# Expert weights reloaded in pieces, closer attention-only windows, casts moved to the first stage

### What does this kernel compute?

```python
xn = layernorm(x)
# attention
q, k, v = (xn @ W.T + b for W, b in ((Wq, bq), (Wk, bk), (Wv, bv)))   # split in 16 heads
probs = softmax(where(causal, q @ k.T / sqrt(128), -inf))
attn = (probs @ v) @ Wo.T + bo
# experts
logits = xn @ router_w + router_b
topk_vals, topk_idx = top_k(logits, 2)
full_w = scatter(softmax(topk_vals), topk_idx)                         # [tokens, 8]
h = einsum('td,edf->etf', xn, expert_w) + expert_b[:, None, :]
combined = einsum('etf,te->tf', silu(h), full_w)
y = xn + combined @ proj_w + proj_b
ffn = norm_w * y / sqrt(mean(y * y) + 1e-6)
return x + attn + ffn
```

### What was edited?

The windows become shorter (64, 74, 74, 74, 40 in place of 70, 135, 135, 135, 40). Each row block of `W` is loaded in pieces: `LAST[e]` is the first tile at which no later tile can need expert e, and the next phase's weights of expert e are loaded from that tile on, e = 0 after tile 16, e = 1 after 32, then 34, 35, 36, 37 and 38; those of expert 7 (`LATE`) are loaded in the first tiles of the phase that uses them, and waited for at its tile 16. The casts to `po` run in the first stage. The reload of `po` into `W` now waits also until the first rows of y are gathered (`d_y`), and the first load of `cat` is issued before it, into a place that was `qt0` and `kt0`. The bias rows are loaded a phase ahead.

```diff
@@ -58,7 +58,11 @@
 NSTEP = NH * NT
 PHASES = NC4
 MOE_MM = ND + 1
-WINDOWS = (70.0, 135.0, 135.0, 135.0, 40.0)
+
+
+LAST = [min((e + 1) * NT, (2 * S + 127 * (e + 1)) // 128) for e in range(E)]
+LATE = E - 1
+WINDOWS = (64.0, 74.0, 74.0, 74.0, 40.0)
 
 
 def step_weight(i):
@@ -255,8 +259,8 @@
 
 
     es_e = ExitStack()
+    cat = sb("cat_s", [128, NH * 256], BF16, es_e)
     yb = [sb(f"yb{i}", [128, D], F32, es_e) for i in range(2)]
-    cat = sb("cat_s", [128, NH * 256], BF16, es_e)
     cT = sb("cT", [128, D], BF16, es_e)
     xb = [sb(f"xb{i}", [128, D], F32, es_e) for i in range(2)]
     nwb = sb("nwb", [128, D], BF16, es_e)
@@ -283,6 +287,7 @@
     d_xgr = [sem(f"d_xgr{i}") for i in range(4)]
     d_po, d_pw, d_wo = sem("d_po"), sem("d_pw"), sem("d_wo")
     d_W = [sem(f"d_W{j}") for j in range(ND)]
+    d_late = sem("d_late")
     d_q = [sem(f"d_q{i}") for i in range(2)]
     d_k = [sem(f"d_k{i}") for i in range(2)]
     d_v = [sem(f"d_v{i}") for i in range(2)]
@@ -403,6 +408,10 @@
             q.wait_ge(v_y, m + 1)
             q.dma_start(out=dy[s * 128:(s + 1) * 128, c * 512:(c + 1) * 512], in_=ys[m % 3][:]
                         ).then_inc(s_y[m % 3], 16)
+
+        def cat_load(b):
+            q.dma_start(out=three(cat.ap(), 256),
+                        in_=dcat[:, :, b * 256:(b + 1) * 256].rearrange("h d t -> d h t")).then_inc(d_cat, 16)
 
         for m in range(3):
             xg_load(m)
@@ -422,21 +431,22 @@
             if g == DONE[NM - 1][0]:
                 y_store(NM - 1)
 
+                q.wait_ge(p_s, UBASE[(NH - 1) * NT])
+                q.wait_ge(p_pv, (NH - 1) * 8)
+                q.wait_ge(s_ot[0], 16 * ((NH - 1) * 4 + 1))
+                cat_load(0)
+
                 q.wait_ge(d_po, 16 * 16)
+                q.wait_ge(d_y, 32)
                 for j in range(ND):
-                    q.wait_ge(p_w, PHASES * ND - ND + j + 1)
+                    q.wait_ge(p_w, j + 1)
                     q.dma_start(out=W[j][:], in_=dpo[j]).then_inc(d_pw if j < 8 else d_wo, 16)
-
-        def cat_load(b):
-            q.dma_start(out=three(cat.ap(), 256),
-                        in_=dcat[:, :, b * 256:(b + 1) * 256].rearrange("h d t -> d h t")).then_inc(d_cat, 16)
 
         def x_load(t):
             q.dma_start(out=xb[t % 2][:], in_=dx[t * 128:(t + 1) * 128, :]).then_inc(d_xb[t % 2], 16)
 
         q.wait_ge(s_ot[0], 16 * NH * 4)
         q.wait_ge(s_ot[1], 16 * NH * 4)
-        cat_load(0)
         x_load(0)
         x_load(1)
         for t in range(NT):
@@ -459,9 +469,14 @@
             of = dwv[n] if n < NC4 else dwqk[n - NC4]
             q.dma_start(out=wr[n % 3][:], in_=of, max_dma_last_dim=2048).then_inc(d_wr[n % 3], 16)
 
-        def experts(k):
-
-            q.dma_start(out=W[k % ND][:], in_=dew[k], max_dma_last_dim=2048).then_inc(d_W[k % ND], 16)
+        def experts(k, lo, hi, to):
+
+            q.dma_start(out=W[k % ND][:, lo * 512:hi * 512], in_=dew[k, :, lo * 512:hi * 512],
+                        max_dma_last_dim=2048 if hi - lo == E else 512 * (hi - lo)).then_inc(to, 16)
+
+        def cast_piece(k, group):
+            q.wait_ge(p_g, group)
+            q.dma_start(out=dpo[k], in_=dpw[k] if k < 8 else dwo[k - 8], max_dma_last_dim=2048).then_inc(d_po, 16)
 
         def gather(s):
             if s >= 4:
@@ -480,7 +495,12 @@
         q.wait_ge(a_xn, 14)
         weights(2)
         weights(3)
+
+        for k in range(5):
+            cast_piece(k, 19 + 3 * k)
         weights(4)
+        for k in range(5, 10):
+            cast_piece(k, 20 + 3 * k)
         weights(5)
         for r in range(3):
             q.wait_ge(s_xn[r], 16 * ((NT + 2 - r) // 3))
@@ -489,13 +509,20 @@
         for k in range(8):
             for s in range(5 * k, min(5 * k + 5, NS)):
                 gather(s)
+                if s < 4:
+                    cast_piece(10 + s, 51 + 4 * s)
+            if k == 0:
+                cast_piece(14, 69)
+                cast_piece(15, 73)
             if 6 + k < 12:
                 weights(6 + k)
 
-            experts(8 + k)
+            experts(8 + k, 0, E, d_W[8 + k])
         q.wait_ge(p_g, NG)
         for j in range(8):
-            experts(j)
+            experts(j, 0, LATE, d_W[j])
+        for j in range(8):
+            experts(j, LATE, E, d_late)
 
 
         for r in range(4):
@@ -505,18 +532,28 @@
         for b in range(2):
             q.memset(ebs[b][:], 0.0)
         q.drain()
+        def bias_rows(c):
+            q.dma_start(out=ebs[c % 2][0:E, :], in_=deb[:, c * 512:(c + 1) * 512]).then_inc(d_eb[c % 2], 16)
+
+        bias_rows(0)
+        bias_rows(1)
         for c in range(NC4):
-            if c >= 2:
-                q.wait_ge(p_moe, (c - 1) * NS)
-            q.dma_start(out=ebs[c % 2][0:E, :], in_=deb[:, c * 512:(c + 1) * 512]).then_inc(d_eb[c % 2], 16)
             if c:
+
                 for j in range(ND):
-                    q.wait_ge(p_w, (c - 1) * ND + j + 1)
-                    experts(c * ND + j)
-
-            for k in range(4 * c, 4 * c + 4):
-                q.wait_ge(p_moe, c * NS + 2 + 8 * (k % 4))
-                q.dma_start(out=dpo[k], in_=dpw[k] if k < 8 else dwo[k - 8], max_dma_last_dim=2048).then_inc(d_po, 16)
+                    q.wait_ge(p_moe, c * NS + j // 2)
+                    if j == 0 and c + 1 < NC4:
+                        bias_rows(c + 1)
+                    experts(c * ND + j, LATE, E, d_late)
+            if c + 1 < NC4:
+
+                for j in range(ND):
+                    q.wait_ge(p_moe, c * NS + LAST[0] + j)
+                    experts((c + 1) * ND + j, 0, 1, d_W[j])
+                for e in range(1, LATE):
+                    q.wait_ge(p_moe, c * NS + LAST[e])
+                    for j in range(ND):
+                        experts((c + 1) * ND + j, e, e + 1, d_W[j])
 
         for r in range(3):
             q.wait_ge(s_y[r], 16 * ((NM + 2 - r) // 3))
@@ -678,7 +715,9 @@
                     q.wait_ge(d_xgt[m % 3], 16 * (m // 3 + 1))
                     place[m, "x2"] = q.lower_val(place[m] * 2)
                 if s == 0 and j < ND:
-                    q.wait_ge(d_W[j], 16 * (ph + 1))
+                    q.wait_ge(d_W[j], 16 + 16 * LATE * ph)
+                if s == NT and j == 0:
+                    q.wait_ge(d_late, 16 * (8 + ND * ph))
                 if j == ND:
                     if s == 0:
                         q.wait_ge(d_eb[ph % 2], 16 * (ph // 2 + 1))
@@ -690,7 +729,7 @@
                     continue
                 mm = q.matmul(psM[m % 2][:, :], xgt[m % 3][:, j * 128:(j + 1) * 128],
                               W[j][:, bass.ds(place[m], 512)], start=j == 0, stop=False)
-                if s == NS - 1:
+                if m == NM - 1:
                     mm.then_inc(p_w, 1)
                 reg = place[m, "x2"]
                 nc.free_register(reg.__class__(name=mm.ins.ins[0].regref, engine=PE))
```

### What did one profiled run look like?

How to read it: one execution, slowest core, us unless ns; L and a number is a source line. 1 busy time by engine, 2 the same in 40 slices (tenths; PEclk the granted TensorE clock), 3 DMA queues, 4 the chain that set the end, 5 groups by cost and what they waited for, 6 DMA issues and landing times.

```text
span 2579.6 us, 43116 instructions; the slowest of 8 cores (2556.3 to 2579.6 us)
## 1 busy us (share of the span) xinstructions
PE 2308.4 (89%) x13454; PEld 1196.8 (46%) x13454; DVE 1148.3 (45%) x2368; ACT 891.2 (35%) x1719; POOL 390.6 (15%) x244
## 2 busy tenths in 40 slices
PE   4899999999997899768998689986899859999999
PEld 2454444444444454444544445544455424444444
DVE  4550011111116445675456764656646516454444
ACT  3511111111115444565445654455544511111110
POOL 0000011111101000200002000020000025566563
PEclk8899999999997899779998789987899879999999
DMA  9953488888639676995758977689766684444442
GB/s 251 249 91 71 107 189 187 181 188 192 170 116 146 152 181 180 171 180 136 181 158 169 171 149 190 164 178 170 156 179 171 198 279 154 158 171 173 162 147 98
DMA packets 282787, 433.06 MB, mean 168 GB/s; under 512 B 49200, under 2 KB 231248, under 8 KB 272336
## 3 DMA queue, kind: packets, MB, share of 16 engines
q0 software_dynamic: 119712, 164.70, 36.8%
q1 hardware_dynamic: 144432, 257.21, 32.2%
q10 hardware_dynamic: 18432, 8.40, 1.3%
HBM read 432.93 MB, written 116.39 MB: 213 GB/s over the span
## 4 chain that ended last, share of the span: by engine, by line
PE 77%; DMA 8%; ACT 4%; DVE 4%; issue 4%; DVEq 3%; ACTq 1%; POOL 0%; SPq 0%; POOLq 0%
PE psM L691 19%; PE psG L642 17%; PE psE L811 8%; PE psE L798 8%; PE psG L603 8%; PE psO L748 5%; PE psS L714 4%; PE psP L731 3%; DMA xgt<-xg 3%; DMA cat<-ot 2%; ACT pr L1189 2%; PE psT L579 2%; DVEq L996 1%; PE psM L685 1%; DVE nmax L992 1%
## 5 line engine op out<-in xcount | busy, mean ns | idle before, releaser
L691 PE MATMUL psM<-W,xgt 128*128 x2496 | 605.4, 383 | 22.8 <-DMA xgt<-xg 18.0
L642 PE MATMUL psG<-xnT,wr 128*128 128x512 bf16 x2048 | 448.6, 379 | 0.0
L992 DVE TENSOR_REDUCE nmax<-psS 128x1 f32<-128x1024 f32 (+7 forms) x256 | 253.1, 989 | 277.2 <-PE psS L718 153.2
L1189 ACT ACTIVATE pr<-psS,nmax 128x1024 bf16<-128x1024 f32 (+7 forms) x384 | 331.1, 862 | 120.8 <-DVE nmax L992 119.4
L691 PEld LDWEIGHTS psM<-W,xgt 128*128 128x128 bf16 x2496 | 236.4, 98 | 272.1 <-issue 40.3
L642 PEld LDWEIGHTS psG<-xnT,wr 128*128 128x128 bf16 x2048 | 198.7, 98 | 232.5
L731 PE MATMUL psP<-cb_s,pr 128*128 128x128 bf16 x2176 | 210.2, 238 | 89.2 <-ACT pt L1206 38.3
L714 PE MATMUL psS<-kt,qt 128*128 128x512 bf16 (+3 forms) x640 | 211.3, 400 | 80.3 <-ACT pr L1189 77.6
L1206 ACT COPY pt<-psP 128x128 bf16<-128x128 bf16 (+7 forms) x256 | 163.4, 638 | 306.4 <-PE psP L731 304.5
L731 PEld LDWEIGHTS psP<-cb_s,pr 128*128 128x128 bf16 x2176 | 161.0, 107 | 185.3 <-issue 152.7
L603 PE MATMUL psG<-wr,xnT 128*128 128x512 bf16 x1024 | 234.8, 391 | 3.6 <-DMA wr<-wv 3.6
(11 more groups left out here) (137 smaller groups left out, 2087.1 us busy)
## 6 DMA issues: line engine op xcount, KB each, us to landing
xgt<-xg SPq DMA_DIRECT2D x156, 512.0 KB, 4.6
W<-ew POOLq DMA_DIRECT2D x64, 1024.0 KB, 51.0
xg<-xgst SPq DMA_DIRECT2D x39, 512.0 KB
y<-ys SPq DMA_DIRECT2D x156, 128.0 KB, 4.8
xt<-x SPq DMA_DIRECT2D x16, 1024.0 KB, 10.3
wr<-wqk POOLq DMA_DIRECT2D x8, 2048.0 KB, 24.4
qk<-gst SPq DMA_DIRECT2D x128, 128.0 KB
W<-po SPq DMA_DIRECT2D x16, 1024.0 KB, 29.9
```

Source lines behind the costliest of these rows:

```text
L642: mm = q.matmul(psG[n % 5][:, :], wr[chunk % 3][:, j * 512 + hl * 128:j * 512 + (hl + 1) * 128], xnT[:, j * S + nk * 512:j * S + (nk + 1) ...
L691: mm = q.matmul(psM[m % 2][:, :], xgt[m % 3][:, j * 128:(j + 1) * 128], W[j][:, bass.ds(place[m], 512)], start=j == 0, stop=False)
L992: q.tensor_reduce(nmax[:, 2 * b:2 * b + 1], psS[:, o:o + n], AX.X, ALU.max, negate=True).then_inc(v_max, 1)
L1189: q.activation(pr[g % 3][:, lo:hi], psS[:, o:o + hi - lo], AF.Exp, bias=nmax[:, 2 * b + half:2 * b + half + 1], accum_out=rsum[:, 2 * b + ...
```

### How fast was the old version?

| | before |
|---|---|
| median of 3 runs | 2590.51 us (2584.76 to 2601.81) |
| the profiled execution | 2581.2 us |
| its span, slowest core | 2579.6 us (the eight: 2556.3 to 2579.6) |
| mean granted clock of that core | 0.930 |
| PE busy | 2308.4 us, 89% |
| DVE, ACT, POOL busy | 1148.3, 891.2, 390.6 us |
| share of TensorE in the chain that ended last | 77% |
| of DMA in it | 8% |

### What did the forecast say?

It took TensorE as full inside phases but unfilled in windows of attention alone, where weight loads saturate DMA. About 90 us gained, less 10 to 15 us of waits, end near zero: about minus 75 us, so 2515 us, between 2482 and 2562.

### Faster or slower?

The kernel now needs 0.67% more time.

The kernel after takes 2614.23 us (median of 11 runs), the kernel before, run beside it, 2597.29 us. The ratio is 1.0067, with a 95% interval of 1.0035 to 1.0099: slower by 0.7%, where 3% less was forecast. In some executions of any of these kernels the cores of one die show a lower granted clock and take some per cent longer; the ratios, and the medians of the experiments, leave those out.

The account below looks back on a forecast made before the run.

Parts of the forecast that it names:

- A unit of attention costs 1.0 us in a window and 0.5 us in a phase, so moving 189 units gains about 90 us: Middle stage: attention moved from windows between phases into phases saves 189 us there, adds 95 us inside, gains about 90 us.
- The load fits barely; 10 to 15 us off for waits: Next weights' load: about 90 us of full DMA use barely fits phase end and window; late weights and token tiles cost 10 to 15 us.
- Moving the casts frees in the phases what the early pieces use: Phases: taking the output-weight casts out makes room for the early weight pieces; no size of its own.
- At the end near zero: Tail: the output-weight reload starts behind the gather with less to compete, for a gain near zero.
- The other side as I named it: Phase weight loads: 128 small loads or small packets come some 60 us late, three times, giving about 2680 us; slower: chance 0.05.

### Why was the prediction wrong?

**The main cause.** The change does not take load off the DMA engines; it moves it beside work that needs them. Two bills outweigh the gain of the shorter windows. First, sixteen casts of the output weights, put into the first stage, made it 59 us longer: the first expert product came at 906.3 us in place of 847.1 (means of eight cores), at 849.8 us with the casts put back into the phases, and at 856.4 us with them left out, where the kernel took 2571.1 us. Second, the loads of the next weights, which run in the last tiles of a phase, in the window and in the first tiles of the next phase, cost 76 us, about 51 of them in the phases: without those loads the stretch of products falls from 1130.9 to 1055.1 us and the kernel to 2526.9 us, from 2614. Before, that stretch was 1176.0 us, so most of a possible 121 us was lost there. What is left, 45 us, does not pay for the 59 us of the first stage: 59 less 45 is the 14 us by which the mean span of the cores grew (2583.5 against 2569.8 us).

**"A unit of attention costs 1.0 us in a window and 0.5 us in a phase, so moving 189 units gains about 90 us": right in mechanism, and about right in size.** Without reloads the three windows between phases fell from 408 to 218 us and the four phases grew from 770 to 840 us. 70 us on 189 units are 0.37 us each, and the gain is 121 us, by the starts of the first and last products. In this comparison the phases are also rid of the casts and of reloads, so 0.37 is a lower bound, and 121 us an upper one; between the two kernels with casts and piece loads in the phases, one with windows of 74 and one with 135, the gain is 72 us. A unit of attention alone costs 1.0 us also where the DMA engines are nearly idle (73 us for 74 units at a DMA share of 0.2), and 1.1 us at a share of 1.3 (80 us): the weight load is hardly what makes the windows slow.

**"The load fits barely; 10 to 15 us off for waits": the step that failed in the middle, mis-sized by a factor of five or more (76 us).** I had asked mainly whether the weights arrive in time. They did: the products waited 0 to 4.2 us for weights, by core, in the kernel after. What suffers is what shares the engines with them. The token tiles of 512 KB each, loaded two tiles ahead, landed in 3.9 to 5.6 us while pieces came one to a tile (1060 to 1090 us of the slowest core) and in 8.3 to 18.1 us once they came in bursts, from tile 32 on, and TensorE waited for them 39.1 us in the mean of the cores, against 14.9 before and 1.0 without reloads. That is 38 of the 76 us. Of the rest, 16 us are longer waits of attention's products for ScalarE and VectorE, and 20 us are TensorE busy for longer, at a mean granted clock of 0.932 in place of 0.958. Why attention waited longer was not tried; ScalarE waited 14 to 18 us, by core, for attention's own stores with the reloads and 0 to 1.8 us without. The DMA share of 0.57 and 0.68 within a phase of the kernel before looked like room for more; it was an average, and the bursts stood at 1.3 to 1.4.

**"Moving the casts frees in the phases what the early pieces use": the step that failed in the first stage, a term put at nothing.** I gave the casts no price where they went, and they cost 50 to 59 us there. There the DMA share was 0.37 at 180 to 210 us with TensorE full, which looks free, but with the casts it rose to 1.07 and stayed above 1 for 200 us. Then gathers behind casts and weights in GpSimd's queue landed in 56.8 us in place of 17.3 us (medians of the slowest cores) and stopped TensorE for 38.4 us in the mean of the cores, where before it waited for nothing. (Stores of V came late too, but of ScalarE's 98.9 us of waits for them only 5.7 us reached TensorE.) Nor did moving them free anything that helped in the phases: with the casts put back, four to a phase, the first stage regained 56 us and the stretch of products lost 69 us, the time staying at 2612 us.

**"At the end near zero": right.** From the last expert product to the end the cores took 546.7 us before and 546.3 us after. Whether the reload had less to compete with, the reason given, was not tested; TensorE still has a stretch with 6.4 of 30 us busy there.

**The other side as I named it** was 128 small loads a phase coming 60 us too late for their window. It had the right object and the wrong victim: the weights were on time, GpSimd's 305 us of issuing made up 1% of the chain that ended last, and the small packets were not the cause. Cut into packets four times as long, with less than half as many packets in GpSimd's queue, the kernel took 2636 us, slower still. The Trainium skill, DMA: Bandwidth & Descriptors, section Specifications, puts the least size for full rate at 512 B. The profile agrees as far as it goes: GpSimd's queue took 46.1% of the engines' span with most of its packets under 512 B and 39.4% with the longer ones, but the time of this kernel did not hang on it.

### What carries over to other kernels?

Before moving a transfer into a stretch that seems to have DMA to spare, ask which small transfers, each awaited soon after it is issued, share the engines there and how few buffers stand between them and the bottleneck engine. "Does it arrive in time" is only half of the question; the other half is what arrives late because of it, and a leave-it-out run answers it for each moved transfer. If prefetch goes in early, spread it one piece at a time over the phase instead of issuing bursts as soon as they are allowed, or deepen the buffers of what it delays; neither was tried here. In this kernel only expert 0's and expert 7's pieces come one or two to a tile; the rows of the other six come free only from tile 32 of 39 on, so spreading theirs would carry them into the window and the next phase.

### What did the runs show of the hardware?

Longer packets can hurt a neighbour. With packets of 512 elements in place of 128, GpSimd's queue needed 39.4% in place of 46.1% of the engines' span, and yet token tiles on SyncE's queue, 4.5 us in the median, took up to 30.1 us to land on the slowest core in place of 18.1 us, and their longest wait rose from 9.3 to 20.8 us. Issuing such a load takes 0.3 us on SyncE in the median. The longest issue, by core, was 4.3 to 5.6 us without reloads, 6.5 to 10.7 us in the kernel before, 6.3 to 9.6 us in the kernel after and 10.9 to 15.7 us with the longer packets. So heavy traffic in one queue goes with later landings and longer issues in the other; against the kernel before, the issues got longer only with the longer packets. The Trainium skill, DMA: Bandwidth & Descriptors, section Queues, rings and completion order, says that an engine takes turns between its queues but finishes a packet of several descriptors before it changes over; longer turns would fit the longer stops. No run here shows the turns themselves, so this reading is argued only.
